# Two layers of a transformer on eight cores: FFN weights turned in the MLP's up phases, and layer 1 as one stream by token blocks

**Profiler page.** One profiled execution on the slowest core, in us unless ns is written; L12 is line 12 of the kernel. 1 busy time (PEld: TensorE's weight loads), 2 busy tenths in 40 slices (PEclk: granted clock), 3 DMA queues, 4 the chain that ended last, 5 costly groups with the idle time before them and its releaser, 6 DMA issues.

```text
span 2242.2 us, 29798 instructions; the slowest of 8 cores (2213.5 to 2242.2 us)
## 1 busy us (share of the span) xinstructions
PE 1992.9 (89%) x10108; PEld 846.3 (38%) x10108; DVE 1341.5 (60%) x2249; ACT 781.7 (35%) x1107; POOL 405.6 (18%) x553
## 2 busy tenths in 40 slices
PE   5997798899999997679999999959999998989997
PEld 1333244344444443234444444424432222233443
DVE  2678666565646465088888888824324444427885
ACT  1573334551515142012122221200018888823222
POOL 5222142223432324000000000110012223220000
PEclk9999899999999998889999999979999999999999
DMA  9994469758482719961112211291010000085011
GB/s 150 152 196 61 99 137 174 132 125 242 114 257 74 233 60 203 212 128 36 38 40 45 45 36 37 47 189 48 1 30 9 1 1 1 1 129 97 38 47 67
DMA packets 283253, 209.34 MB, mean 93 GB/s; under 512 B 224608, under 2 KB 228960, under 8 KB 282592
## 3 DMA queue, kind: packets, MB, share of 16 engines
q0 software_dynamic: 41472, 102.80, 21.8%
q1 hardware_dynamic: 241632, 104.63, 21.8%
HBM read 174.36 MB, written 38.27 MB: 95 GB/s over the span
## 4 chain that ended last, share of the span: by engine, by line
PE 52%; DVE 17%; ACT 9%; issue 7%; SPq 6%; DMA 5%; POOL 3%; DVEq 1%; POOLq 0%; ACTq 0%
PE ps L287 39%; PE ps L407 8%; ACT BIG L686 7%; DVE BST L773 3%; SPq L1292 3%; SPq L1267 2%; DMA XST<-w_gate 2%; PE ps L498 2%; PE ps L291 1%; DMA BIG<-BIG 1%; DVE QSC L968 1%; DVE QG L960 1%; PE ps L481 1%; POOL BIG L1251 1%; DVE ROT L1107 1%
## 5 line engine op out<-in xcount | busy, mean ns | idle before, releaser
L287 PE MATMUL ps<-BIG 128*128 128x512 f16 x5568 | 1243.0, 383 | 132.4 <-DMA BIG<-Wq 28.0
L287 PEld LDWEIGHTS ps<-BIG 128*128 128x128 f16 x5568 | 539.9, 99 | 813.3 <-issue 222.8
L686 ACT ACTIVATE BIG<-ps 128x1024 f16<-128x1024 f32 (+1 forms) x320 | 259.3, 938 | 35.0 <-PE ps L481 34.9
L407 PE MATMUL ps<-BIG 128*128 128x512 f16 x1024 | 235.0, 391 | 39.4 <-DMA BIG<-w2scr 34.7
L1056 DVE RECIPROCAL XST<-ps 128x512 f32<-128x512 f32 x32 | 107.4, 3357 | 168.9 <-PE ps L501 168.2
L287 PE MATMUL ps<-BIG,KVN 128*128 128x512 f16 (+1 forms) x768 | 160.8, 369 | 22.8 <-DVE bct L1018 21.7
L407 PEld LDWEIGHTS ps<-BIG 128*128 128x128 f16 x1024 | 101.2, 100 | 171.5 <-issue 61.8
L649 ACT ACTIVATE BIG<-ps,consts_f_s 128x512 f16<-128x512 f32 x128 | 86.8, 685 | 150.8 <-PE ps L287 150.5
L498 PE MATMUL ps<-BIG 128*64 128x512 f16 (+3 forms) x640 | 120.5, 370 | 19.5 <-POOL BIG L1251 18.4
L773 DVE BATCH_NORM_STATS2 BST<-ps 128x6 f32<-128x512 f32 x128 | 82.9, 690 | 82.0 <-PE ps L291 78.0
L481 PE MATMUL ps<-BIG 64*128 64x512 f16 (+3 forms) x640 | 115.5, 352 | 13.5 <-ACT BIG L686 11.2
(11 more groups left out here) (185 smaller groups left out, 1975.9 us busy)
## 6 DMA issues: line engine op xcount, KB each, us to landing
BIG<-w2scr SPq DMA_DIRECT2D x128, 256.0 KB, 5.2
wgoA<-bct POOLq DMA_DIRECT2D x33, 256.0 KB, 4.7
w2scr<-W POOLq DMA_DIRECT2D x32, 256.0 KB, 7.1
BIG<-W POOLq DMA_DIRECT2D x32, 256.0 KB, 18.7
y<-BIG SPq DMA_DIRECT2D x16, 512.0 KB, 2.7
XST<-w_gate POOLq DMA_DIRECT2D x12, 512.0 KB, 11.1
BIG<-xT POOLq DMA_DIRECT2D x32, 128.0 KB, 22.6
ROT<-w_gate POOLq DMA_DIRECT2D x8, 512.0 KB, 9.7
```

What stands on the lines that cost most here:

```text
L287: last = h.matmul(bank, lhs[j], rhs[j][b], start=(j == 0), stop=(j == n - 1 and extra is None))
L407: last = h.matmul(DB[j][half], blk(G3, k2, 512, j * 128, j * 128 + 128), blk(WAB, k2 % 8, 1024, half * 512, half * 512 + 512), start=(k2 = ...
L686: h.activation(prob(n)[:, :, q0:512], PSW[n % 2][:, :].rearrange("p (h c) -> p h c", c=512)[:, :, q0:512], AF.Exp).then_inc(*ac.inc("attn" ...
```

**Starting point.**

| | us |
|---|---|
| device time, median of 3 runs | 2251.75 (2237.57 to 2487.60) |
| the profiled execution, its own time | 2243.78 |
| its span in the profile, slowest core | 2242.2 |
| PE busy in the span | 1992.9 (89%) |
| DVE busy | 1341.5 (60%) |
| ACT busy | 781.7 (35%) |
| POOL busy | 405.6 (18%) |

**Task.**

```python
# layer 0: x = LN(x + attn0(x)); x = LN(x + ffn0(x));   layer 1: x = LN(x + attn1(x)); x = LN(x + ffn1(x))
def attn0(x, ...):                       # kernelized (tanh features) attention, then a GELU MLP of width 4096
    ...
    a = _ln(out, ga, ba)
    return a + (gelu(a @ W1 + b1) @ W2 + b2) + x
def ffn0(x, w_gate, w_up, w_down):       # inputs and weights rounded to FP4 by blocks of 16; inner width 2816
    h = silu(fp4_linear(x, w_gate)) * fp4_linear(x, w_up)
    return fp4_linear(h, w_down)
def attn1(x, attn_W, attn_b, out_W, out_b):   # 16 heads of 64, causal
    q, k, v = split(x @ attn_W + attn_b)
    prob = softmax(where(mask, k·q / sqrt(64), -10000))
    return (prob · v) @ out_W + out_b
def ffn1(x, W_r, W_k, W_v, mu_r, mu_k):
    x_prev = shift(x, 1 token)
    xr = mu_r * x + (1 - mu_r) * x_prev;  xk = mu_k * x + (1 - mu_k) * x_prev
    return sigmoid(xr @ W_r.T) * (relu(xk @ W_k.T) ** 2 @ W_v.T)
```

**Modification.** Gate and up of the FFN get another layout: chunks 4 and 5 go to columns of G1 whose activations the MLP is done with, and are turned in the up phases of token blocks 2 and 3; chunks 0 to 2 go to columns of W1 and are turned in the last up phase, as its chains leave those columns; only chunk 3 is turned in the last down phase. x2 is turned tile by tile from its copy in DRAM while the FFN runs.

Layer 1 has no stage ends any more. Attention goes by token blocks (block 0 for all head pairs, then block 1, and so on). 24 chains make Q, K and V of block 0, the first eight of them ahead of the FFN's last down chain; the Q, K and V chains of later blocks and the output projections of tiles 0 to 11 are put between the attention steps (PLACE), each in two halves of four matmuls. ACT evicts Q, K and V, where DVE did, and the bias of V is added after attention. The heads' output sums have one pair of PSUM banks instead of two (the other pair belongs to the chains), and DVE copies them out before it divides. For tiles 0 to 11 DVE also adds x2, normalizes, and mixes block 0. Tiles 12 to 15 are projected between the first chains of the mixing FFN. The LayerNorms of layer 1 take their root by a power on POOL instead of ACT's Sqrt.

```diff
-        STEPS = [(t, qc, kt, max(0, kt * 128 - qc * CW)) for t in range(NH // 2) for qc in range(QC)
+        STEPS = [(t, qc, kt, max(0, kt * 128 - qc * CW)) for qc in range(QC) for t in range(NH // 2)
                  for kt in range(4 * (qc + 1))]
...
+        FLOW = q_chains(0) + k_chains(0) + v_chains(0)
+        PLACE = {}
+        for u in range(32):
+            qc, t = divmod(u, 8)
+            if qc < 2:
+                own = (q_chains(qc + 1) + k_chains(qc + 1) + v_chains(qc + 1))[3 * t:3 * t + 3]
+            elif qc == 2 and t < 4:
+                own = k_chains(3)[2 * t:2 * t + 2] + [("o", t, 0), ("o", t, 1)]
+            elif qc == 2:
+                own = (q_chains(3) + v_chains(3))[4 * t - 16:4 * t - 12]
+            else:
+                own = [("o", 4 + t, 0), ("o", 4 + t, 1)]
+            n0, steps = STEPS.index((t, qc, 0, 0)), 4 * (qc + 1)
+            for m in range(2 * len(own)):
+                at = 0 if m < 2 else 1 + (m - 2) * (steps - 1) // (2 * len(own) - 2)
+                PLACE.setdefault(n0 + at, []).append((len(FLOW) + m // 2, m % 2))
+            FLOW += own
...
-        def gate_up(c, up):
-            base, w = (32768 + c * 8192, 512) if c < 4 else ((0, 512) if c == 4 else (8192, 256))
-            return BIG[:, base + up * 8 * w:base + (up + 1) * 8 * w].rearrange("p (f n) -> p f n", n=w)
-
-        def down(k2):
-            b = 12288 + k2 * 1024 if k2 < 20 else 65536 + (k2 - 20) * 1024
-            return BIG[:, b:b + 1024]
+        def gate_up(c, up, ft):
+
+            if c < 4:
+                return blk(G4 if ft < 4 else GV, ft % 4, MLP, c * 1024 + up * 512, c * 1024 + up * 512 + 512)
+            at, w = (up * 512, 512) if c == 4 else (1024 + up * 256, 256)
+            return blk(G1, ft, T, at, at + w)
...
+            def flow(i, half):
+
+                kind, a, b = FLOW[i]
+                bank = PSW[3][:, i % 2 * 512:i % 2 * 512 + 512]
+                if half == 0:
+                    if i >= 2 and FLOW[i - 2][0] == "o":
+                        e.wait_ge(dv.at("flow", "sum", *FLOW[i - 2][1:]))
+                    elif i >= 2:
+                        e.wait_ge(ac.at("flow", i - 2))
+                    if kind == "o":
+                        e.wait_ge(w_ld.at("oproj"))
+                        e.wait_ge(row_l0["outb"].at("all"))
+                        e.wait_ge(dv.at("attn", "out", a // 4 * 8 + 7))
+                    else:
+                        e.wait_ge(l0_ld["aw" + kind].at("all"))
+                        e.wait_ge(x2_tr[a // 4 if kind == "v" else a].at("all"))
+                for ft in range(4 * half, 4 * half + 4):
+                    if kind == "q":
+                        last = h.matmul(bank, square(0, ft, b * 128, b * 128 + 128), blk(x2t(a), ft, CW),
+                                        start=(ft == 0), stop=(ft == 7))
+                    elif kind == "k":
+                        last = h.matmul(bank, square(1, ft, b * 128, b * 128 + 128), blk(x2t(a), ft, CW),
+                                        start=(ft == 0), stop=(ft == 7))
+                    elif kind == "v":
+                        last = h.matmul(bank, blk(x2t(a // 4), ft, CW, a % 4 * 128, a % 4 * 128 + 128),
+                                        square(2, ft, b * 512, b * 512 + 512), start=(ft == 0), stop=(ft == 7))
+                    else:
+                        last = h.matmul(bank, q_at(a // 4, ft)[:, a % 4 * 128:a % 4 * 128 + 128],
+                                        square(3, ft, b * 512, b * 512 + 512), start=(ft == 0), stop=False)
+                if half:
+                    if kind == "o":
+                        last = h.matmul(bank, ones[0:1, 0:128], BR[0:1, 1056 + b * 512:1568 + b * 512],
+                                        start=False, stop=True)
+                    last.then_inc(*mm.inc("flow", i))
+            for i in range(8):
+                flow(i, 0)
+                flow(i, 1)
             downs(TT - 1)
-
-            e.wait_ge(l0_ld["awqk"].at("all"))
-            for i in range(64):
-                qk, qc, t = i // 32, i // 8 % 4, i % 8
-                if i < 4:
-                    e.wait_ge(ac.at("ffn", "silu", 95))
-                    e.wait_ge(dv.at("ffn", "h", 95))
-                else:
-                    e.wait_ge(dv.at("qkv", "qk", i - 4))
-                e.wait_ge(x2_tr[qc].at("all"))
-                chain([PS[i % 4][:, :]],
-                      [blk(QKW, 8 * qk + ft, 1024, t * 128, t * 128 + 128) for ft in range(FT)],
-                      [[blk(G4, ft, T, qc * CW, qc * CW + CW)] for ft in range(FT)]
-                      ).then_inc(*mm.inc("qkv", "qk", i))
-            e.wait_ge(l0_ld["awv"].at("all"))
-            e.wait_ge(row_l0["abv"].at("all"))
-            for tt in range(TT):
-                b = (tt % 2) * 2
-                e.wait_ge(dv.at("qkv", "qk", 63) if tt < 2 else dv.at("qkv", "v", tt - 2))
-                chain([PS[b][:, :], PS[b + 1][:, :]],
-                      [blk(G4, ft, T, tt * 128, tt * 128 + 128) for ft in range(FT)],
-                      [[blk(WAB, ft, 1024, 0, 512), blk(WAB, ft, 1024, 512, 1024)] for ft in range(FT)],
-                      (ones[0:1, 0:128], [BR[0:1, 0:512], BR[0:1, 512:1024]])).then_inc(*mm.inc("qkv", "v", tt))
-            ends("qkv")
-            begin(e, "attn")
+            for i in range(8, 24):
+                flow(i, 0)
+                flow(i, 1)
...
-                if n >= 2:
-                    e.wait_ge(ac.at("attn", "p", n - 2))
+                e.wait_ge(ac.at("attn", "p", n - 2) if n >= 2 else ac.at("ffn", "silu", 95))
+                if n < 2:
+                    e.wait_ge(dv.at("ffn", "h", 95))
+                e.wait_ge(ac.at("flow", CHAIN["q", qc, t]))
...
-                if kt == 0 and u >= 2:
-                    e.wait_ge(dv.at("attn", "out", u - 2))
-                o = PSW[2 + u % 2]
+                e.wait_ge(ac.at("flow", CHAIN["v", kt, t // 4]))
+                if kt == 0:
+                    e.wait_ge(dv.at("attn", "free", u - 1) if u else dv.at("ffn", "sum", TT - 1))
+                o = PSW[2]
...
-            for n in range(len(STEPS)):
-                if n + 2 < len(STEPS):
+            for n in range(LAST + 1):
+                if n + 2 <= LAST:
                     scores(n + 2)
+                for i, half in PLACE.get(n, ()):
+                    flow(i, half)
                 values(n)
-            ends("attn")
-            begin(e, "oproj")
...
+            def projection(tt):
+
+                pair = PSW[2 + tt % 2]
+                if tt == 12:
+                    e.wait_ge(dv.at("attn", "free", 31))
+                elif tt == 13:
+                    e.wait_ge(dv.at("flow", "sum", 11, 1))
+                else:
+                    e.wait_ge(ac.at("oproj", "ln", tt - 2))
+                e.wait_ge(dv.at("attn", "out", 31))
+                e.wait_ge(x2_ld[tt % 4].at("oproj", tt))
                 chain([pair[:, 0:512], pair[:, 512:1024]],
...
+            def evicted(i):
+
+                kind, a, b = FLOW[i]
+                src = PSW[3][:, i % 2 * 512:i % 2 * 512 + 512]
+                e.wait_ge(mm.at("flow", i))
+                if kind == "q":
+                    h.activation(q_at(a, b), src, AF.Identity, bias=cols["abq"][:, b:b + 1], scale=0.125
+                                 ).then_inc(*ac.inc("flow", i))
+                elif kind == "k":
+                    h.activation(k_at(a, b), src, AF.Identity, bias=cols["abk"][:, b:b + 1]
+                                 ).then_inc(*ac.inc("flow", i))
+                elif kind == "v":
+                    h.activation(v_at(a, b), src, AF.Identity).then_inc(*ac.inc("flow", i))
+            for i in range(8):
+                evicted(i)
             deviation("ffn", TT - 2)
+            for i in range(8, 13):
+                evicted(i)
             deviation("ffn", TT - 1)
-            ends("qkv")
-            begin(e, "attn")
+            for i in range(13, 24):
+                evicted(i)
             for n, (t, qc, kt, q0) in enumerate(STEPS):
                 e.wait_ge(mm.at("attn", "s", n))
                 if n >= 4:
                     e.wait_ge(mm.at("attn", "v", n - 4))
                 h.activation(prob(n)[:, :, q0:512], PSW[n % 2][:, :].rearrange("p (h c) -> p h c", c=512)[:, :, q0:512],
                              AF.Exp).then_inc(*ac.inc("attn", "p", n))
-            ends("attn")
-            begin(e, "oproj")
-
+                for i, half in PLACE.get(n - 2, ()):
+                    if half and FLOW[i][0] != "o":
+                        evicted(i)
+            for n in (LAST - 1, LAST):
+                for i, half in PLACE.get(n, ()):
+                    if half and FLOW[i][0] != "o":
+                        evicted(i)
...
+            for u in range(32):
+                qc, t = divmod(u, 8)
+                tile = t if qc == 2 and t < 4 else 4 + t if qc == 3 else None
+                if tile is not None:
```

(192 more changed lines are left out.)

247 lines of the change are left out of this document (116 added, 131 removed).

**Effect.** The edit saved 3.4% of the run time.

The changed kernel takes 2171.88 us (median of 4 runs, 2163.0 to 2286.26) beside 2247.71 us of the old one on the same chip: a ratio of 0.9664 with a 95% interval of 0.9579 to 0.9749, so 3.4% faster, some 75 us. In some executions, whatever the kernel, the cores of one die are granted a lower clock and take longer (here 2286.26 us and, of the old kernel, 2487.60 us); the ratio and all later comparisons leave these out. The forecast was 2085 us.

What follows compares the result with a forecast made beforehand. PE was taken to bound the kernel in three stretches: W2 waits in the MLP, layer 1's idle gap, and attention paced with ACT. Layer 1 loses 132 us (782 to 650), the MLP 27: 160 off 2245 gives 2085 us, range 2045 to 2140.

Steps and rivals of the forecast that it cites:

- Early transposes of gate and up: MLP's last down phase: most transposes move into up phases, 30 us saved, up to 5 us lost again in the FFN.
- The idle gap of 23 us before layer 1: Before layer 1, PE idle: the gap goes as x2 lies ready; late K weights may give 5 us back.
- The 24 chains ahead of attention: Q, K and V of block 0: 43 us at 0.222 us a matmul, about 5 in a wait PE had anyway.
- Attention at 385 us: Layer 1 attention with 96 chains (170 us of PE) put in: 385 us, from 297; PE alone needs 350 to 420.
- pacing by both engines: Attention steps: a full step takes 0.87 us, paced by PE and ACT together, where 0.67 us would do.
- Evictions on ScalarE and the single pair of output banks: Attention: 72 evictions come to ACT; waits at the single pair of output banks counted only in the slower case.
- The strongest way to the other side: Chains break the pairing and add output bank waits, DVE delays the end: attention 500 us; without MLP gain, about 2240 total.
- Projections and mixing behind attention: End of layer 1: the last four projections cost 16 us and mixing stays at 206 us.

**Why the forecast had the direction right and the size wrong.**

The forecast said that 160 us would go; 75 went. Faster was right, and 2172 us lies above the range of 2045 to 2140. The main cause of the measured outcome: in the stream attention takes 463 us, bound by the matrix engine's own work, so that most of what left the stages around it came back inside it. From the FFN's last gate and up chains to the end 780 us became 735, so 45 less where 132 had been forecast; most of the rest of the gain is the 33 us of the earlier weight transposes.

- **Early transposes of gate and up: 27 to 30 us forecast, about 35 measured.** The mechanism was right. The MLP's last down phase went from 105.6 to 66.0 us, as PE's wait for tiles of W2, its second weight matrix, fell from 34.7 to 6.9 us. With the transposes alone put back into it the phase took 106.8 us, and the cores' median span was 33 us longer. The third down phase and the last up phase, which now carries most of them, are together 4 to 5 us longer. The FFN lost nothing to the transposes of x2 in its queue (503.2 and 503.9 us).
- **The idle gap of 23 us before layer 1 goes, "as x2 lies ready": time right, reason wrong.** (x2 is the FFN's result, the input of Q, K and V.) The 22.6 us wait stood before the FFN's last down chain, not before Q, K and V. The old kernel's chain of waits there reads:

```profile
1466.34 15.56 DMA BIG<-BIG
1482.15 121.85 PE ps L287 x556
```

  The transposes of the last tile's hidden activations (issued at L1329), for which that down chain waits, ran while the Q and K weights were being loaded, and the last one needed 15.56 us. In the changed kernel the K weights are issued only behind those transposes, and the same one takes 2.75 us:

```profile
1443.77 2.75 DMA BIG<-BIG
```

  Eight chains also stand in the place of the wait, and PE then waited between 0 and 2.9 us, by core, for the K and V weights, where 5 had been forecast. Which of the two, the later load or the chains, matters more was not run.
- **The 24 chains ahead of attention: their price right, one term missing.** Forecast were 43 us for them, 5 of these in a wait that PE had anyway, and 5 for late weights; they took 42. But the 188 us that the forecast called Q, K and V held the FFN's last down chain too, and it does not go away:

```profile
1454.62 9.66 PE L350 MATMUL ps<-BIG 128*128 128x512 f16 x44
```

  From the last gate and up chains to the first scores it went from 211.5 to 51.5 us, 8 more than forecast. That the last down phase of the MLP did 10 us better than forecast hides this in the total, and that is luck.
- **Attention at 385 us: this step failed.** It took 463. The forecast read 0.87 us for a full step in the old trace, set against it three pairs at 0.222 us, called the difference pacing by both engines, and counted half of it as room for the chains. Most of that room was not there: a step costs the matrix engine its 0.87 us even when nothing holds it up. With the exponentials cut to a quarter of their columns, and so with ScalarE out of the way, the old kernel's attention still took 266.2 of its 297.3 us, and 14 of these were waits for VectorE, GpSimd and ScalarE. So between 31 and 45 us could be filled. The changed kernel is that plus the chains: 266 us for the steps, and 197 (463.1 less 266.2) for 792 chain matmuls. At 0.222 us those are 176; each of the 152 places where a chain cuts in adds a change of form at 0.1 us, 15 us, and some 6 are left, of which 5 are waits (19.0 us recorded beside 14.0). Forecast were 170 for the chains and 215 for the steps. Even with 420 us for the matrix engine alone, the upper end of what it had reckoned, the sum was too low: that left 250 for the steps, where 266 were measured (the short steps on the diagonal cost more than their share of columns: one of 128 columns 0.40 us, and a quarter of 0.87 is 0.22), and it had nothing for the changes of form around the chains.
- **What a step's extra 0.2 us are.** A step has three pairs of matmuls: scores, values and ones. A matmul or pair that follows one of the same form starts 0.22 to 0.24 us later, one that follows another form (64x128 for scores, 128x64 for values, 128x128 for chains) 0.31 to 0.34. With the same matmuls in another order, three more changes at 152 places, attention took 73 us more: 18 of them waits for VectorE (other waits fell by 3), some from a clock of 0.98, and by what is left about 50 the changes. The Trainium skill, TensorEngine Tiling (Array Packing), section Tiling Modes, says that changing the tiling mode drains the engine. By that rule each step pays twice and each inserted chain once more; the runs agree, at 0.1 us a change. That it is a drain and not some other part of the change, no run here shows.
- **Evictions on ScalarE and the single pair of output banks: no cost of weight, as forecast.** With the exponentials of the changed kernel cut to a quarter of their columns, ScalarE's busy time in attention was 160 instead of 320 us, and attention took 451.3 us, 12 less. PE waited 6.8 us for the output banks. The strongest way to the other side that had been named was that chains break the pairing of the matmuls and add waits at the output banks, for 500 us of attention. That did not come: the pairs stay pairs (starts 3 ns apart), and what is paid is the change between them.
- **Projections and mixing behind attention: 222 us forecast, 220.4 measured** (270.7 before).

Was it worth it to spread the chains? With the Q, K and V chains in a row, at one or two places of a token block instead of between its steps, attention took 520.2 us and the kernel 2218.82. Spreading them brings 57 us, more than the 31 to 45 us that the old attention had to fill. Going by token blocks makes units of four steps (0.87, 0.72, 0.56 and 0.40 us of PE by their columns, 2.5 in all), shorter than VectorE's division of 5.8 us, and without chains in them PE waits: the recorded waits were 56 us beside 19. The clock granted over attention was 0.92 beside 1.00 as well.

**What to carry to other kernels.**

Before work is put into an engine's gaps, find how wide the gaps are: cut the other engine's part and see what the stage takes then. An ideal price from another stage (here 0.222 us for a matmul in a long chain) doesn't hold where matmuls of different tile forms alternate; take it from the start-to-start times of just that sequence, and count a change of form for each place where a chain cuts in. A transfer off the path is best placed where no other needs the queue and the DMA engines: moving most of the weight transposes into the up phases gave 33 of the 75 us. And when a stage's time is split up for a forecast, check that all of its matmuls belong to the stage: here 44 of another one, 9.7 us, hid in it.

**What the runs showed of the hardware.**

- Start to start, with 512 columns: 0.216 us inside a chain of 128x128 matmuls, 0.24 from a 128x64 pair to the next, 0.31 to 0.34 at each change between 64x128, 128x64 and 128x128. Halves of a pair start 3 ns apart.
- In a stretch of attention without chains, where PE was busy 12.75 of 20 us and waited for VectorE again and again, the clock was granted at 0.55, near the 1.2 GHz level (0.5), and at 1.00, 2.4 GHz, in the next stretch with PE full. With the same work spread evenly it was 1.00 over the 463 us. The Trainium skill, TensorE: Matmul & The Clock Gate, Part 1, says that the gate follows how busy PE has been; the rows agree.
- A DMA transpose from SBUF to SBUF took 15.56 us beside weight loads by tiles of 256 KB and 2.75 us without them.
